# Key masks of two groups' width in a graph kernel's counting stage: one mask quad shared by neighbouring groups, and no closing matmul per group

**Trace summary.** The page is one execution under the profiler, slowest core; times in us unless marked ns, Lnnn a source line. Parts: engine busy times, 40 slices in busy tenths (PEclk is TensorE's granted clock), DMA queues, the critical chain, the costliest instruction groups (busy, mean ns, idle before and its releaser), DMA issues.

```text
span 1180.7 us, 14821 instructions
## 1 busy us (share of the span) xinstructions
PE 782.9 (66%) x2859; PEld 417.2 (35%) x2859; DVE 429.5 (36%) x1286; ACT 351.4 (30%) x723; POOL 473.5 (40%) x518
## 2 busy tenths in 40 slices
PE   5899416455358555745768519767787586874887
PEld 3666202122114222311324205433543343532656
DVE  6588405344236343523441301320330231410446
ACT  2343518255037314412322014011212112201251
POOL 3000360632651452355334740667076476476000
PEclk9899658776669777966869759978897897986999
DMA  7212330211320221122132320333033233135203
GB/s 201 72 36 72 92 96 1 81 46 35 89 72 14 59 81 46 41 81 76 54 117 90 92 69 0 90 89 99 9 99 89 64 91 88 54 99 80 20 1 109
DMA packets 47768, 82.45 MB, mean 70 GB/s; under 512 B 14287, under 2 KB 31712, under 8 KB 47712
## 3 DMA queue, kind: packets, MB, share of 16 engines
q0 software_dynamic: 23040, 62.95, 19.1%
q1 hardware_dynamic: 22272, 15.15, 4.2%
q10 hardware_dynamic: 2400, 3.67, 0.9%
HBM read 71.72 MB, written 9.75 MB: 69 GB/s over the span
## 4 chain that ended last, share of the span: by engine, by line
PE 38%; issue 17%; another core or an unknown queue 16%; DVE 10%; DVEq 10%; ACT 5%; ACTq 3%; DMA 0%; PEldq 0%
PE BIG L852 11%; PE AG L959 6%; PE BIG L997 5%; PE SM L904 5%; DVE oh_key L1347 4%; DVEq L1347 4%; PE BIG L813 3%; PE SM L1028 3%; DVEq L1358 2%; PE AG L824 2%; PE SM L824 2%; DVE onehot L1375 1%; ACTq L693 1%; ACT oh_row L693 1%
## 5 line engine op out<-in xcount | busy, mean ns | idle before, releaser
L609 POOL DMA_INDIRECT ring<-message_table,rows x480 | 464.0, 967 | 620.1 <-PE AG L959 346.0
L997 PE MATMUL BIG<-oh_key,oh_row 128*128 x572 | 158.1, 393 | 172.9 <-issue 117.2
L1347 DVE TENSOR_SCALAR oh_key<-iota,lists 128x400 f16 x572 | 157.5, 330 | 222.0 <-issue 164.0
L959 PE MATMUL AG<-ring,onehot 128*128 x564 | 166.4, 434 | 108.1 <-issue 56.2
L997 PEld LDWEIGHTS BIG<-oh_key,oh_row 128*128 x572 | 59.5, 104 | 265.0 <-issue 247.8
L959 PEld LDWEIGHTS AG<-ring,onehot 128*128 x564 | 66.3, 119 | 200.3 <-issue 172.5
L693 ACT ACTIVATE oh_row<-iota,lists 128x128 f32 x320 | 104.1, 392 | 88.0 <-issue 55.3
L1375 DVE TENSOR_TENSOR onehot<-dst,iota_b 128x512 f16 x141 | 59.4, 425 | 185.6 <-issue 88.6
L852 PE MATMUL BIG<-fT,half_a 128*128 128x512 f32 (+1 forms) x192 | 86.8, 606 | 30.9 <-ACT fT L759 30.8
L904 PE MATMUL SM<-half_b,late 128*128 128x256 f32 x400 | 94.0, 385 | 1.3 <-ACT late L764 0.6
L852 PE MATMUL BIG<-half_b,half_a 128*128 128x512 f32 (+2 forms) x200 | 77.7, 545 | 14.6 <-issue 7.0
(11 more groups left out here) (193 smaller groups left out, 639.9 us busy)
## 6 DMA issues: line engine op xcount, KB each, us to landing
ring<-message_table,rows POOLq DMA_INDIRECT x480
message_table<-late SPq DMA_DIRECT2D x10, 512.0 KB, 3.5
out<-X SPq DMA_DIRECT2D x24, 128.0 KB
X<-in_x SPq DMA_DIRECT2D x5, 512.0 KB, 5.7
half_a<-in_f ACTq DMA_DIRECT2D x1, 1024.0 KB
half_b<-in_f ACTq DMA_DIRECT2D x1, 1024.0 KB
message_table<-late SPq DMA_DIRECT2D x2, 384.0 KB, 2.9
half_a<-in_w_ih_t ACTq DMA_DIRECT2D x1, 768.0 KB
```

What stands on the lines that cost most here:

```text
L609: nc.gpsimd.indirect_dma_start(ring[:, to * W:(to + 1) * W], None, table, bass.IndirectOffsetOnAxis(ap=rows4[:, k:k + 1], axis=0)).then_in ...
L959: mm = nc.tensor.matmul(AG[b % 2][:, :], tile_of(hots, j), rows[:, 2 * j * W:2 * (j + 1) * W].bitcast(F16), start=not more and j == 0, sto ...
L997: mm = nc.tensor.matmul(b[:, 0:GC], rows[:, 2 * j * P:2 * (j + 1) * P].bitcast(F16), keys[:, 2 * j * GC:2 * (j + 1) * GC].bitcast(F16), st ...
L1347: last = nc.vector.tensor_scalar(ones_of[:, j, :], iota16[:, :], key4[:, j:j + 1], float(-g * GC), ALU.subtract, ALU.is_equal)
```

**Timings so far.**

| what | value |
|---|---|
| time, median of 3 | 1186.46 us (1179.95 to 1187.46) |
| profiled execution: time, span | 1182.53 us, 1180.7 us |
| mean granted TensorE clock | 0.815 |
| TensorE busy (weight loads apart) | 782.9 us |
| VectorE busy | 429.5 us |
| ScalarE busy | 351.4 us |
| GpSimd busy | 473.5 us |
| counting stage, first to last count matmul | 129.6 to 607.4 us |

**Computes.**

```python
# x (3125, 256), src, dst, edge_type_2 (100000), 2 relations
def gnn(feat, src, dst, rel, ...):
    S = feat[src]
    msgs[rel == r] = relu(relu(S @ W_rel[r].T + b_rel[r]) @ W_rel[r].T + b_rel[r])
    agg = segment_sum(msgs, dst, 3125)
    i, f, g, o = split(agg @ W_ih.T + b_ih + b_hh, 4)
    hn = sigmoid(o) * tanh(sigmoid(i) * tanh(g))
    return relu(relu(hn @ W1.T + b1) @ W2.T + b2) @ W3.T + b3
x = x + gnn(layernorm(x), src, dst, edge_type_2, ...)
x = x + ffn(layernorm(x))   # the 1561 rows of highest weight go through gelu(x @ w1 + b1) @ w2 + b2
```

**Modification.** The key masks become 800 wide: columns 0 to 399 are the keys of group g, columns 400 to 799 those of group g + 1. The mask of a group's last quad then also serves the first matmuls of the next group, which follow in line (`count_next`); only a group without new quads (`none`) has a mask made of its own. The counts' `big_full` is given by the first matmul of the next group in place of the closing matmul, which only the last group keeps. There are 2 slots of masks instead of 3, each of twice the width, one semaphore `hot_used` instead of two, and VectorE tracks in registers after which use a slot is free. The plan's word has two more bits per group. 21 of the 50 entries of `AHEAD` change, most of them by 1 or 2, one by 8.

```diff
-    KR = 3
+    KR = 2
-    AHEAD = (1, 1, 2, 2, 3, 3, 4, 4, 4, 8, 13, 15, 25, 30, 32, 45, 47, 49, 57, 62, 67, 71, 72, 73, 76, 76, 77,
+    AHEAD = (1, 1, 2, 2, 3, 3, 3, 3, 3, 8, 11, 15, 24, 31, 31, 37, 46, 47, 55, 63, 64, 67, 72, 73, 76, 76, 77,
...
-        iota16 = sb("iota16", [P, GC], F16)
+        iota16 = sb("iota16", [P, 2 * GC], F16)
...
-        hot_used = [sem(f"hot_used{i}") for i in range(2)]
+        hot_used = sem("hot_used")
...
-            def count_visit(g, b, more):
+            def key_slot():
+                v = pe.snap(hot_seen, min_val=1, max_val=HG * QP + HG + 1)
+                at_keys = pe.snap((v % KR) * (16 * GC), min_val=0, max_val=(KR - 1) * 16 * GC)
+                return key_bytes[:, ds(at_keys, 16 * GC)]
...
+            def count_mine(b):
+                pe.reg_add(hot_seen, hot_seen, 1)
                 pe.wait_ge(hot_ready[0], hot_seen)
...
+                pe.wait_ge(rows_ready, rows_in)
+                rows, keys = row_slot(0), key_slot()
+                for j in range(4):
+                    if j == 2:
                         pe.wait_ge(hot_ready[1], hot_seen)
...
+                    mm = nc.tensor.matmul(b[:, 0:GC], rows[:, 2 * j * P:2 * (j + 1) * P].bitcast(F16),
+                                          keys[:, 4 * j * GC:(4 * j + 2) * GC].bitcast(F16),
+                                          start=False, stop=False, skip_group_check=True)
+                    if j == 0:
+                        mm.then_inc(rows_used, 1)
+                mm.then_inc(hot_used, 1)
+                pe.reg_add(rows_in, rows_in, 1)
+
+            def count_next(g):
+                b = big("counts", g)
+                pe.wait_ge(hot_ready[0], hot_seen)
+                if g == 0:
+                    pe.wait_ge(rows_ready, 1)
+                rows, keys = row_slot(1), key_slot()
+                for j in range(4):
+                    if j == 2:
+                        pe.wait_ge(hot_ready[1], hot_seen)
+                    mm = nc.tensor.matmul(b[:, 0:GC], rows[:, 2 * j * P:2 * (j + 1) * P].bitcast(F16),
+                                          keys[:, (4 * j + 2) * GC:(4 * j + 4) * GC].bitcast(F16),
+                                          start=j == 0, stop=False, skip_group_check=True)
+                    if j == 0 and g:
+                        mm.then_inc(big_full, 1)
+                mm.then_inc(hot_used, 1)
 
             def count(g):
...
-                b = big("counts", g)
-                count_visit(g, b, False)
+                none = (groups_of[g // PACK] >> (16 + g % PACK)) & 1
+                b = BIG[at[("big", "counts", g)] % 4]
                 with pe.If(more > 0):
                     with pe.Fori(0, more):
-                        count_visit(g, b, True)
-                nc.tensor.matmul(b[:, 0:2], zeros[:, 0:P], zeros[:, 0:2], start=False, stop=True,
-                                 skip_group_check=True).then_inc(big_full, 1)
+                        count_mine(b)
+                if g + 1 < HG:
+                    pe.reg_add(hot_seen, hot_seen, none)
+                    count_next(g + 1)
+                else:
+                    nc.tensor.matmul(b[:, 0:2], zeros[:, 0:P], zeros[:, 0:2], start=False, stop=True,
+                                     skip_group_check=True).then_inc(big_full, 1)
...
             def make_keys_of(g):
...
-                slot = dve.snap((v % KR) * (4 * GC), min_val=0, max_val=(KR - 1) * 4 * GC)
-                ones_of = oh_key[:, ds(slot, 4 * GC)].rearrange("p (t n) -> p t n", t=4)
+                slot = dve.snap((v % KR) * (8 * GC), min_val=0, max_val=(KR - 1) * 8 * GC)
+                ones_of = oh_key[:, ds(slot, 8 * GC)].rearrange("p (t n) -> p t n", t=4)
                 key4 = keyT[:, ds(c, 4)]
-                for h in range(2):
-                    dve.wait_ge(hot_used[h], v)
-                    for j in (2 * h, 2 * h + 1):
-                        last = nc.vector.tensor_scalar(ones_of[:, j, :], iota16[:, :], key4[:, j:j + 1],
-                                                       float(-g * GC), ALU.subtract, ALU.is_equal)
-                    last.then_inc(hot_ready[h], 1)
+                dve.wait_ge(hot_used, dve.snap(use_before, min_val=1, max_val=HG * QP + 2 * HG + 2))
+                for j in range(4):
+                    last = nc.vector.tensor_scalar(ones_of[:, j, :], iota16[:, :], key4[:, j:j + 1],
+                                                   float(-g * GC), ALU.subtract, ALU.is_equal)
+                    if j % 2:
+                        last.then_inc(hot_ready[j // 2], 1)
                 dve.reg_add(hot_seen, hot_seen, 1)
+                dve.reg_add(units, units, 1)
+                dve.reg_mov(use_before, last_use)
+                dve.reg_mov(last_use, units)
 
             def count_visits(g):
 
+                if g == 0:
+                    make_keys_of(-1)
...
-                with dve.Fori(0, more + 1):
+                none = dve.snap((groups_of[g // PACK] >> (16 + g % PACK)) & 1, min_val=0, max_val=1)
+                some = dve.snap((groups_of[g // PACK] >> (18 + g % PACK)) & 1, min_val=0, max_val=1)
+                dve.reg_add(key_col, key_col, some * 4)
+                with dve.Fori(0, more + none):
                     make_keys_of(g)
                     dve.reg_add(key_col, key_col, 4)
                 dve.reg_sub(key_col, key_col, 4)
+                dve.reg_add(units, units, some)
+                dve.reg_mov(last_use, units)
```

More of the change, by code:

```diff
@@ L57, in build @@
     ROUNDS = 32 // BITS
-    AHEAD = (1, 1, 2, 2, 3, 3, 4, 4, 4, 8, 13, 15, 25, 30, 32, 45, 47, 49, 57, 62, 67, 71, 72, 73, 76, 76, 77,
-             78, 78, 79, 81, 82, 82, 83, 83, 84, 85, 86, 86, 87, 87, 89, 90, 90, 90, 90, 91, 92, 92, 93)
+    AHEAD = (1, 1, 2, 2, 3, 3, 3, 3, 3, 8, 11, 15, 24, 31, 31, 37, 46, 47, 55, 63, 64, 67, 72, 73, 76, 76, 77,
+             79, 79, 79, 81, 82, 82, 83, 83, 84, 84, 85, 86, 87, 87, 89, 90, 90, 90, 90, 91, 94, 94, 94)
     SHARE = 5
@@ L141, in build @@
         diag_lists = prep[:, 6 * TW:8 * TW].rearrange("p (c n) -> p c n", n=P)
-        lists = sb("lists", [P, 3 * TW + 4 * P])
+        KEYS = KR * 4 * GC
+        keys_and_lists = sb("keys_and_lists", [P, KEYS - TW + 3 * TW + 4 * P])
+        lists = keys_and_lists[:, KEYS - TW:]
         dstT = lists[:, 0:TW]
@@ L146, in build @@
         ranges = lists[0:1, 3 * TW:3 * TW + 2 * P]
-        oh_key = sb("oh_key", [P, KR * 4 * GC], F16)
+        oh_key = keys_and_lists[:, 0:KEYS].bitcast(F16)
+        assert 4 * 4 * D <= 2 * (KEYS - TW)
         key_bytes = oh_key[:, :].bitcast(U8)
@@ L560, in _ @@
             pool.wait_ge(consts, 10)
-            nc.gpsimd.iota(iota16[:, :], pattern=[[1, GC]], base=0, channel_multiplier=0,
+            nc.gpsimd.iota(iota16[:, :], pattern=[[1, 2 * GC]], base=0, channel_multiplier=0,
                            allow_small_or_imprecise_dtypes=True).then_inc(consts, 1)
@@ L702, in rows_of @@
             def rows_of(w):
-                word = act.value_load(plan[0:1, 1, w:w + 1], min_val=0, max_val=BYTE ** PACK - 1)
-                more = (word >> 8) + (word & (BYTE - 1))
+                word = act.value_load(plan[0:1, 1, w:w + 1], min_val=0, max_val=16 * BYTE * BYTE - 1)
+                more = ((word >> 8) & (BYTE - 1)) + (word & (BYTE - 1))
                 with act.If(more > 0):
@@ L930, in _ @@
             pe.sem_inc(rows_used, RR)
-            pe.sem_inc(hot_used[0], KR)
-            pe.sem_inc(hot_used[1], KR)
+            pe.sem_inc(hot_used, 1)
             quads_in = pe.alloc_register("pe_quads_in")
@@ L938, in _ @@
             hot_seen = pe.alloc_register("pe_hot_seen")
-            key_at = pe.alloc_register("pe_key_at")
             rows_in = pe.alloc_register("pe_rows_in")
-            for reg, value in ((quads_in, 2), (seen, 1), (onehot_at, 8 * P), (hot_seen, 1), (key_at, 8 * GC), (rows_in, 2)):
+            for reg, value in ((quads_in, 2), (seen, 1), (onehot_at, 8 * P), (hot_seen, 1), (rows_in, 2)):
                 pe.reg_mov(reg, value)
@@ L982, in segment @@
                                      skip_group_check=True).then_inc(agg_full, 1)
-            def count_visit(g, b, more):
-                pe.wait_ge(hot_ready[0], hot_seen)
[L986 to L992, removed]
-                for h in range(2):
-                    if h:
-                        pe.wait_ge(hot_ready[1], hot_seen)
-                    for j in (2 * h, 2 * h + 1):
[L997 to L1005, removed]
@@ new lines, in key_slot, with row_slot @@
+            def key_slot():
+                v = pe.snap(hot_seen, min_val=1, max_val=HG * QP + HG + 1)
+                at_keys = pe.snap((v % KR) * (16 * GC), min_val=0, max_val=(KR - 1) * 16 * GC)
+                return key_bytes[:, ds(at_keys, 16 * GC)]
+            def row_slot(ago):
+                row = pe.snap(rows_in, min_val=2, max_val=HG * QP + 1)
+                at_rows = pe.snap(((row - ago) % RR) * (8 * P), min_val=0, max_val=(RR - 1) * 8 * P)
```

(21 more changed lines are left out.)

**Outcome.** Slower: a run takes 2.2% more time than it did.

| | before | changed |
|---|---|---|
| median | 1185.04 us (10 runs, 1167.04 to 1198.13) | 1201.8 us (10 runs, 1195.81 to 1214.39) |
| ratio | | 1.0224, 95% interval 1.0165 to 1.0284 |
| last eviction of a count bank begins | 614.20 us | 625.16 us |
| from there to the end of the trace | 566.5 us | 588.7 us |

The change made the kernel about 2.2% slower; 1161 us had been forecast. The ratio leaves out slow executions, those more than 1.5% above the fastest of their kernel, which are half of the ten of the kernel before, and so is larger than the 1.014 that the two medians give. The profiled execution of the changed kernel took 1215.9 us, 1.2% above its median, so the two traces differ by 33 us where the medians differ by 17. Of the 33 us, 11 lie in the counting stage and 22 behind it.

The account below looks back on a forecast made before the run. In the counting stage (480 of 1181 us), what an engine has to issue was taken to count more than its busy time. From 1186 us, 13, 10 and 2 us were subtracted, giving 1161 us, range 1135 to 1187.

Parts of the forecast that it names:

- register instructions for VectorE alone: Counting stage, VectorE: about four more register instructions per mask and six per group take back most of the issue saved.
- The closing matmuls: Counting stage, TensorE: 63 of 64 removed, 11.4 us busy plus 18.3 us idle before them; 13 us booked.
- The key masks: Counting stage, VectorE: 360 masks twice as wide, 425 ns each, replace 572; 10 us booked for fewer waits.
- AHEAD: Shifts of the AHEAD constants, booked as a gain of 2 us.
- The rival named in the prediction: VectorE's costly register instructions, two slots running less ahead, gathers delaying ScalarE's row masks: 1200 us; slower by over 1% given 0.14.
- Behind the counting stage: Everything after 610 us was held to stay as it was, with no time booked.

**Why the prediction was wrong: register instructions of the engine that led the stage were left out of the sum.**

The prediction was 1161 us from 1186 before; measured were 1201.8 us, ratio 1.0224.

**The main cause.** The changed kernel has 379 more register instructions on TensorE in the counting stage, 1158 against 779: three per group for the bit that tells of a group without quads, and more address arithmetic around the matmuls. They carry the main part of the loss; the shifted `AHEAD` has a part too, which overlaps with it (see below). Adding 384 such instructions to the kernel before, with no other change, gave 1211.4 us, ratio 1.0264, and moved the end of the stage by 29.0 us. Taking 348 of them out of the changed kernel, together with 54 waits for masks already made, brought it from 1201.8 to 1190.5 us (ratio 1.0224 to 1.0036) and ended the stage 23.4 us earlier; on a second chip, in a variant with a shorter ScalarE program, the ratio went from 1.0149 to 0.9987. Without them the changed kernel's counting stage ended 12.4 us earlier than that of the kernel before, about half of the 25 us that had been forecast; with them it ended 11.0 us later. The prediction said that what an engine has to issue counts more than how long it is busy. It then counted register instructions for VectorE alone, and none for TensorE, where the diff shows them just as plainly (`key_slot`, `none`).

**The closing matmuls: mis-sized.** The closing matmuls, of which 63 of 64 went, had 11.4 us of busy time and 18.3 us of idle time before them; this was booked as 29.7 us off TensorE, 13 us of it off the path. The busy time went; the idle time was not theirs. In the kernel before, the last branch of the loop over quads stands just ahead of the closing matmul (at 365.0 us, the matmul at 365.16). In the changed kernel the same branch (at 368.4 us) is followed by three more register instructions (368.5 to 368.8 us) and the slot's address, and the first matmul of the next group starts at 369.26 us. There the timeline shows 0.53 us of "issue", in the group ahead 0.24 us, and the idle time before these matmuls is 79.7 us in all. Busy time of counts and closings together fell 9.0 us, idle time rose 21.8 us.

**The key masks: sized well, and of no use.** 360 instructions of 425 ns had been estimated; there were 356 of 432 ns. The prediction held VectorE as busy as before, 153 us against 157.5. That set a count times a mean beside a busy time in which overlapping instructions count once; like with like, busy time on masks fell to 132.9 us from 157.5. The 10 us booked for it did not come: TensorE's count matmuls waited 24.5 us for masks against 22.5 before, and VectorE stood 170.5 us waiting for a free slot, against 41.1 (63.3 in the kernel before with two slots, so the two slots alone explain little of it). Work was taken from an engine that was made to wait, and given to the one it waited for.

**AHEAD: the wrong sign.** 2 us of gain were booked. The new `AHEAD` alone made the kernel before 0.9% slower, and the old one in the changed kernel brought it from 1.0224 to 1.0062 (1201.8 to 1189.8 us). That is more than what the instructions leave over, so the two losses overlap and their shares can't be added. Both undone together were not run, so it stays open whether the shared masks alone would have saved anything.

**The rival named in the prediction** (1200 us) had the right time by the wrong engine: VectorE's register instructions, the two slots, and gathers that fall on ScalarE's row masks. VectorE was ahead, as its 170.5 us of waiting show. Two slots instead of three in the kernel before gave 1.0042, with an interval that holds 1. And count matmuls waited less for row masks than before, 16.4 us against 29.8.

**Behind the counting stage: put at nothing.** The prediction held that everything after 610 us stays. From the last count eviction to the end the changed kernel's trace took 588.7 us against 566.5, and 590.7 with TensorE's program lean. ScalarE stands still for some 30 us while a burst of gathers runs, just ahead of a copy that TensorE waits for (25.2 us), the aggT copy, where before it stood ahead of a gelu activation. GpSimd's next burst, which waits for TensorE, then began after 33.4 us in place of 13.4; those 20 us are nearly the whole loss there. The new `AHEAD` in the kernel before also puts the standstills at aggT copies; the changed kernel with the old `AHEAD` has them there too. ScalarE's 32 extra instructions are not what costs: alone they left the median where it was, 1201.6 us against 1201.5. What fixes the place was not found.

By the Trainium skill, "Perfetto Trace Analysis", section "Per-engine timelines", the profile shows of a sequencer-only instruction its execution alone, not its fetch and decode. The traces here agree as far as they go: neighbouring register instructions of TensorE last 36 ns (median) but start 97 ns apart in the changed kernel's program, and 110 ns apart where they were added. What fills the time between is not in the traces.

**What to carry to other kernels.**

Find the engine whose own instruction stream sets the pace of the stage (idle time ended by "issue", while the others wait for it), and count every instruction that a change adds there, register arithmetic included. Here each moved the end of the stage by 0.05 to 0.08 us (17 to 29 us for 348 to 384 of them), up to twice its duration in the profile. The idle time before a removed instruction is part of a saving only if what causes it goes too; branches and waits stay. Retuned schedule constants are a change of their own, to be costed or undone separately, and they can act far behind the place that was changed.

**What the runs showed of the hardware.**

- Register instructions in a row on TensorE's sequencer start 97 to 110 ns apart (medians) with durations of 32 to 58 ns (medians). 384 of them moved the end of the stage by 29.0 us.
- A VectorE comparison 800 wide in float16 took 432 ns against 330 ns at 400: twice the width for 1.3 times the time.
- ScalarE stood still for 15 to 47 us at a time while GpSimd ran bursts of gathers. In one case, 29.5 us long, the matmuls that its next instruction waits for had ended 24.2 us before it started, and it started 0.7 us after the burst's last gather. Which instruction it stops at differed between kernels whose late stage is the same code; the cause is open.
